# Moving 26 small DMAs of the prologue from SyncE's queue to ScalarE's, with a wait ahead of a GpSimd fill, in a convolution and attention kernel

## The chip, the cores and the metric

The kernel runs on one core of a Trainium2 chip. The metric is the device time of one launch in microseconds (us). The time before is 3476.94 us, the median of three runs (3476.88 to 3480.13).

## What is computed

The input is x, 8 images of 48 channels and 56 x 56 pixels. A layer norm over channels and a relu are followed by 25 multiplicative updates of a non-negative matrix factorization with grouped 3 x 3 convolutions; then come a pointwise MLP, a linear attention over pixels and a quantized feed-forward layer. The change touches only what stands ahead of the 25 updates:

```python
w = jnp.abs(weight)
w = w / (w.sum(axis=(1, 2, 3), keepdims=True) + EPS)
...
h0 = jnp.full((N, O, H, W), 1.0 / O, dtype=x.dtype)
def body(i, h):
    recon = conv_transpose2d(h, w, padding, groups)
    ratio = x / (recon + EPS)
    h = h * conv2d(ratio, w, padding, groups)
    h = h / (h.sum(axis=1, keepdims=True) + EPS)
...
x_norm = layernorm_cf(x, ln1_w, ln1_b)
x = x + nnmf_conv2d(jax.nn.relu(x_norm), w_nnmf)
```

## The kernel before

The program is written engine by engine, each engine with its own list of instructions in program order, joined by semaphores. It has three parts with barriers between them: `prepare` (the prologue, with the first of the 25 updates), `iterate` (the other 24, in a loop over images) and `layers` (the rest).

An image lies in SBUF as 96 partitions (8 rows of 12 channels of a group) by 4 groups by 392 (7 blocks of 8 rows, 56 columns); 24 partitions more hold the halo rows. A convolution is then one matrix product for each group and column tap with a band matrix of 120 x 96: the filter taps, set along a diagonal. Each matrix product is done in three parts with float32r operands (high and low halves).

What happens in `prepare`, by engine:

- SyncE (SP) brings in the raw filter `w_raw` (line 187), and brings x over in two steps: `move(i)` (line 195) rearranges a group of images from DRAM to DRAM (eight DMAs), `load(i)` (line 203) waits for them and loads the group to `xn` (four DMAs for an image). The groups are image 0, image 1, images 2 and 3, images 4 to 7. Between them SP makes the band matrices: once VectorE has sorted the weights (semaphore `kinds_ready`), six DMAs write them to a scratch in DRAM (line 212), and once these have landed (`w_out`), twenty DMAs bring the pieces of the diagonal to the tiles `newton` and `guess` (line 226), which are lent for it; they count up `band_in`. Later SP issues the halo copies (lines 118 and 119).
- VectorE (DVE) normalizes the filter (lines 474 to 478) and sorts it into `ratio`, also lent: three copies from `w_raw` (line 486, the transposed filter), and three from TensorE's transposes in PSUM (line 489).
- GpSimd (POOL) fills constants: the two band tiles with zeros (line 257), ones, biases (line 268), `h` with 1/48 (lines 272 to 275), the sides of the ratio tiles (line 279), and, once `w_out` is complete, the halos of `ratio` (line 282). `fills` counts these.
- ScalarE (ACT) issues 16 parameter DMAs (line 390), loads its table (line 391), copies the ones (line 393), then waits for all fills, copies `h` (line 397), and enters the steps: square of an image (line 421), its standard deviation (lines 404 to 408), in step 1 the high parts of the band matrices (line 440, which waits for `band_in`).
- TensorE (PE) transposes the filter (line 319), sums channels (line 325, mean and variance), and runs the filters (line 109).

The steps are a pipeline over images written out by hand: in step s image s has its mean taken, image s-1 its variance and relu, image s-2 its reciprocal sum, and so on up to image s-6. In step 1 the band matrices are split and the first filter pass runs.

Of the kernel before, what the change touches and what calls it, by code (L numbers as in the profile page):

```python
# [13 lines left out]
CG = CHANNELS // GROUPS  # L14
ROWS = 8
BLOCKS = SIDE // ROWS
CORE = ROWS * CG
TOP, BOTTOM = CORE, CORE + CG
# [4 lines left out]
TAPS = 3  # L23
# [4 lines left out]
CONV, TRANSPOSED = 0, 1  # L28
# [64 lines left out]
def rows_of(tile):  # L93
    return tile.rearrange("p g (b w) -> p (g b) w", w=SIDE)
# [27 lines left out]
def prepare(nc, sem, T, x_dram, ln1_w, ln1_b, w_nnmf, x_scratch, w_scratch):  # L122
# [11 lines left out]
    band = [T["newton"], T["guess"]]  # L134
    band = [b[:].rearrange("p g n -> p (g n)")[:, 0:GROUPS * TAPS * CORE].rearrange("p (t m) -> p t m", m=CORE)
            for b in band]
    by_kind = ratio[0:CG, :, :, :].rearrange("p a g n -> p a (g n)")[:, :, 0:TAPS * GROUPS * TAPS * CG]
    by_kind = by_kind.rearrange("p a (y t m) -> p a y t m", y=TAPS, m=CG)
# [17 lines left out]
    params_in, w_in, w_out, band_in = sem("params_in"), sem("w_in"), sem("w_out"), sem("band_in")  # L156
    ones_ready, ones_copied, eye_ready, bias_ready, fills = sem("ones_ready"), sem("ones_copied"), sem("eye_ready"), sem("bias_ready"), sem("fills")
    band_zero = sem("band_zero")
# [25 lines left out]
    with nc.Block() as block:  # L184
        @block.sync
        def _(sp):
            sp.dma_start(w_raw[:], w_nnmf.rearrange("(g o) i y x -> o g (i y x)", g=GROUPS)).then_inc(w_in, 16)

            x_rows = x_dram.rearrange("n c (b r) w -> r (n c) b w", r=ROWS)
            moved_rows = x_scratch.rearrange("r n g c (b w) -> r (n g c) b w", w=SIDE)  # L190

            def move(i):
                first, last = X_GROUPS[i]
                for r in range(ROWS):
                    sp.dma_start(moved_rows[r, first * CHANNELS:last * CHANNELS],
                                 x_rows[r, first * CHANNELS:last * CHANNELS]).then_inc(x_moved[i], 16)

            def load(i):
                first, last = X_GROUPS[i]
                sp.wait_ge(x_moved[i], 16 * ROWS)  # L200
                for n in range(first, last):
                    for g in range(GROUPS):
                        sp.dma_start(xn[:, n, g, :], x_scratch[:, n, g]).then_inc(x_in[i], 16)

            move(0)


            sp.wait_ge(kinds_ready, 6)
            for kind in (CONV, TRANSPOSED):
                for dy in range(TAPS):  # L210
                    at = dy if kind == CONV else TAPS - 1 - dy
                    sp.dma_start(w_scratch[kind, at], by_kind[:, kind, dy]).then_inc(w_out, 16)
            move(1)
            load(0)
            sp.wait_ge(band_zero, 2)
            sp.wait_ge(w_out, 16 * 2 * TAPS)
            for kind in (CONV, TRANSPOSED):
                for j in range(ROWS):
                    cols = slice(j * CG, (j + 1) * CG)
                    pieces = [((j - 1) * CG, 0, 3)]  # L220
                    if j == 0:
                        pieces = [(TOP, 0, 1), (0, 1, 3)]
                    if j == ROWS - 1:
                        pieces = [((j - 1) * CG, 0, 2), (BOTTOM, 2, 3)]
                    for at, dy0, dy1 in pieces:
                        sp.dma_start(band[kind][at:at + (dy1 - dy0) * CG, :, cols],
                                     w_scratch[kind, dy0:dy1].rearrange("y c t m -> (y c) t m")).then_inc(band_in, 16)
            load(1)
            for i in range(2, len(X_GROUPS)):
                move(i)  # L230
                load(i)

            for step in range(STEPS):
                if (n := image(step, LAG_RATIO)) is not None:
                    sp.wait_ge(S["ratio_ready"], n + 1)
                    halos(sp, ratio[:, n % 2], ratio_halo[n % 2])
                if (n := image(step, LAG_NORM)) is not None:
                    sp.wait_ge(S["h_ready"], n + 1)
                    halos(sp, h[:, n], h_halo)
            sp.wait_ge(h_halo, 32 * IMAGES)  # L240

        @block.gpsimd
        def _(pool):
            done = [0]

            def filled(ins):

                done[0] += 1
                ins.then_inc(fills, 1)
                pool.wait_ge(fills, done[0])  # L250

            filled(pool.memset(eye[:], 0.0))
            pool.affine_select(out=eye[:], in_=eye[:], compare_op=ALU.not_equal, fill=1.0, base=0,
                               pattern=[[-1, CG]], channel_multiplier=1).then_inc(eye_ready, 1)
            pool.wait_ge(eye_ready, 1)
            for kind in (CONV, TRANSPOSED):
                pool.memset(band[kind], 0.0).then_inc(band_zero, 1)
                pool.wait_ge(band_zero, kind + 1)

            filled(pool.memset(ones_row[:], 1.0))  # L260
            cells = ones_row[:].rearrange("p (r c) -> p r c", c=CG)
            filled(pool.affine_select(out=cells, in_=cells, compare_op=ALU.is_ge, fill=0.0, base=0,
                                      pattern=[[-CG, ROWS], [0, CG]], channel_multiplier=1))
            pool.affine_select(out=cells, in_=cells, compare_op=ALU.is_ge, fill=0.0, base=CG - 1,
                               pattern=[[CG, ROWS], [0, CG]], channel_multiplier=-1).then_inc(ones_ready, 1)
            pool.wait_ge(ones_ready, 1)
            for n, value in enumerate((EPS_LN_CF, EPS_NMF, float(np.log(KAPPA)))):
                pool.memset(bias[:, n:n + 1], value).then_inc(bias_ready, 1)
                pool.wait_ge(bias_ready, n + 1)

            planes = h[:].rearrange("p n g (b w) -> p (n g) b w", w=SIDE)
            filled(pool.memset(h[:], 1.0 / CHANNELS))
            filled(pool.memset(planes[TOP:HALOED, :, BLOCKS - 1, :], 0.0))
            filled(pool.memset(planes[TOP:BOTTOM, :, 0, :], 0.0))
            filled(pool.memset(planes[TOP:BOTTOM, :, BLOCKS - 1, :], 1.0 / CHANNELS))

            for tile in (ratio_hi, ratio_lo):
                sides = tile[:].rearrange("p a b w -> p (a b) w")[:, :, 0:PADDED:PADDED - 1]
                filled(pool.memset(sides.bitcast(F32), 0.0))

            pool.wait_ge(w_out, 16 * 2 * TAPS)
            filled(pool.memset(T["ratio"][TOP:HALOED], 0.0))

            pool.wait_ge(S["first_h_hi"], 1)
            pool.tensor_tensor(ratio_lo[:, 0, :, 1:1 + SIDE], rows_of(h[:, 0]), ratio_hi[:, 0, :, 1:1 + SIDE].bitcast(F32),
                               ALU.subtract).then_inc(S["first_h_lo"], 1)
            for step in range(STEPS):
                if (n := image(step, LAG_GUESS)) is not None:
                    pool.wait_ge(S["first_rinv_step"], 4)
                    pool.wait_ge(x_done, n + 1)  # L290
                    if n >= 1:
                        pool.wait_ge(S["ratio_ready"], n)
                    pool.tensor_tensor(guess, xn[:, n], rinv, ALU.mult).then_inc(S["guess_ready"], 1)
                if (n := image(step, LAG_REC)) is not None:

                    pool.wait_ge(rec_step, 2 * n + 2)
                    pool.tensor_tensor(image_of(n), image_of(n), over_groups(rec), ALU.mult).then_inc(x_done, 1)
                if (n := image(step, LAG_UPDATE)) is not None:

                    pool.wait_ge(S["u_ready"], 2 * n + 2)  # L300
                    if n >= 1:
                        pool.wait_ge(S["group_step"], 2 * n)
                    pool.tensor_tensor(pair_sum[:], half(h[0:CORE, n], 0), half(h[0:CORE, n], 1), ALU.add)\
                        .then_inc(S["group_step"], 1)
                    pool.wait_ge(S["group_step"], 2 * n + 1)
                    if n >= 1:
                        pool.wait_ge(S["sum_lo_ready"], n)
                    pool.tensor_tensor(group_sum, pair_sum[:, 0], pair_sum[:, 1], ALU.add).then_inc(S["group_step"], 1)
# [76 lines left out]
        def _(act):  # L385
# [5 lines left out]
            act.preload_act_table_set("natural_log_exp_and_others")  # L391
            act.wait_ge(ones_ready, 1)
            act.activation(ones_r[:], ones_row[:], ACT.Copy).then_inc(ones_copied, 1)
            act.wait_ge(bias_ready, 3)
            act.wait_ge(params_in, 16 * 2 * ROWS)
            act.wait_ge(fills, FILLS)
# [1091 lines left out]
```

## Time and profile before

| | us |
|---|---|
| median of three runs | 3476.94 |
| profiled execution, its own time | 3490.29 |
| its span in the trace | 3488.6 |
| TensorE matmuls busy | 3216.7 (92%) |
| VectorE busy | 2930.6 (84%) |
| ScalarE busy | 1966.1 (56%) |
| GpSimd busy | 1747.1 (50%) |

The span runs from the first instruction to the last in one profiled execution; the time of that execution is 1.7 us above its span. The profiled execution is 13.35 us above the median of the runs. In the page, PE stands for TensorE's matmuls, DVE for VectorE, ACT for ScalarE, POOL for GpSimd, and SPq and ACTq for the queues of SyncE and ScalarE, where a DMA's duration is that of its issue, not of its transfer. A busy share says how long an engine had an instruction in it, not which wait ended last in a stage; for the prologue that is read from timelines.

### The profile page before, as it was taken

Reading aid. Unit: us, or ns where it says so; the run is one execution under the profiler, and the core shown is the slowest. Engines: PE = TensorE matmul, PEld = TensorE weight load, DVE = VectorE, ACT = ScalarE, POOL = GpSimd, SP = SyncE. Lnnn points to the kernel's source line nnn. Section 1 sums busy time; section 2 is a strip of 40 time slices with the busy share of each in tenths; the row PEclk is TensorE's granted clock in tenths of the full one; section 3 lists DMA queues with packets and bytes.
Section 4 is the critical chain, followed back from the end, with each engine's and each line's share of the span. In section 5 each row is a group of like instructions: output and inputs, shape, how many; then the busy total and the mean of one; then the engine's idle time right before and its main releaser. Section 6 shows DMA issues by size and latency. Waiting matters only on the chain. (4 is left out here: it accounts for less than half of the span.)

```text
span 3488.6 us, 46685 instructions
## 1 busy us (share of the span) xinstructions
PE 3216.7 (92%) x16286; PEld 2631.3 (75%) x16286; DVE 2930.6 (84%) x3230; ACT 1966.1 (56%) x2430; POOL 1747.1 (50%) x810
## 2 busy tenths in 40 slices
PE   3766999999999999999999999999999995888886
PEld 2445888888888888888888888888888883544452
DVE  3874999999999999999999999999999996476663
ACT  2524555555555555555555555555555552797783
POOL 2653555555555555555555555555555553333330
PEclk8878999999999999999999999999999997999995
DMA  5100111111111111111111111111111114110200
GB/s 92 32 14 9 20 20 18 20 19 19 19 18 20 19 19 19 18 19 19 19 19 18 19 19 19 19 18 19 19 19 19 18 27 81 28 28 14 41 14 14
DMA packets 88109, 80.74 MB, mean 23 GB/s; under 512 B 43062, under 2 KB 86910, under 8 KB 86910
## 3 DMA queue, kind: packets, MB, share of 16 engines
q1 hardware_dynamic: 87102, 80.15, 14.9%
q8 instruction: 25, 0.41, 0.0%
q14 instruction: 22, 0.18, 0.0%
q10 hardware_dynamic: 960, 0.00, 0.0%
HBM read 19.85 MB, written 14.49 MB: 10 GB/s over the span
## 5 line engine op out<-in xcount | busy, mean ns | idle before, releaser
L782 POOL TENSOR_TENSOR h_lo<-h,h_hi 120x1568 fp32r<-120x1568 f32 x192 | 635.5, 3310 | 1171.5 <-DVE group_sum L732 1142.7
L665 ACT ACTIVATE rinv<-banks,bias 96x784 f32<-96x784 f32 x384 | 350.4, 913 | 1112.9 <-PE banks L109 1095.1
L109 PE MATMUL banks<-ratio_hi,taps_hi 120*96 120x392 f32 x2412 | 843.1, 350 | 16.8 <-DVE ratio_lo L560 8.4
L109 PE MATMUL banks<-ratio_lo,taps_hi 120*96 120x392 f32 x2412 | 840.8, 349 | 0.0
L109 PE MATMUL banks<-ratio_hi,taps_lo 120*96 120x392 f32 x2412 | 839.1, 348 | 0.0
L109 PE MATMUL banks<-h_hi,taps_hi 120*96 120x392 f32 x2304 | 800.2, 347 | 22.9 <-POOL h_lo L782 13.1
L109 PE MATMUL banks<-h_hi,taps_lo 120*96 120x392 f32 x2304 | 799.3, 347 | 0.0
L109 PE MATMUL banks<-h_lo,taps_hi 120*96 120x392 f32 x2304 | 797.5, 346 | 0.0
L792 POOL TENSOR_TENSOR ratio_lo<-ratio,ratio_hi 120x1568 fp32r<-120x1568 f32 x192 | 633.1, 3298 | 0.6 <-ACT ratio_hi L701 0.6
L762 DVE TENSOR_TENSOR h<-h,snorm 96x1568 f32<-96x1568 f32 x192 | 568.8, 2962 | 0.1
L713 DVE SCALAR_TENSOR_TENSOR banks<-banks,rinv 96x784 f32<-96x784 f32 x384 | 374.5, 975 | 180.9 <-ACT rinv L668 180.9
L109 PEld LDWEIGHTS banks<-ratio_hi,taps_hi 120*96 120x96 f32 x2412 | 393.2, 163 | 92.1 <-issue 11.3
L109 PEld LDWEIGHTS banks<-ratio_lo,taps_hi 120*96 120x96 f32 x2412 | 393.0, 163 | 54.2
L109 PEld LDWEIGHTS banks<-ratio_hi,taps_lo 120*96 120x96 f32 x2412 | 394.4, 164 | 51.0 <-issue 0.5
L109 PEld LDWEIGHTS banks<-h_hi,taps_hi 120*96 120x96 f32 x2304 | 373.4, 162 | 74.6 <-issue 24.1
L109 PEld LDWEIGHTS banks<-h_lo,taps_hi 120*96 120x96 f32 x2304 | 373.8, 162 | 52.1
L109 PEld LDWEIGHTS banks<-h_hi,taps_lo 120*96 120x96 f32 x2304 | 374.3, 162 | 50.5
L716 DVE SCALAR_TENSOR_TENSOR banks<-banks,rinv 96x784 f32<-96x784 f32 x384 | 375.9, 979 | 13.2
L757 DVE TENSOR_TENSOR h<-banks,h 96x784 f32<-96x784 f32 x384 | 354.0, 960 | 4.6 <-PE banks L109 4.5
L751 DVE TENSOR_TENSOR ratio<-banks,xn 96x784 f32<-96x784 f32 x384 | 353.5, 960 | 0.0
L668 ACT ACTIVATE rinv<-rinv 96x784 f32<-96x784 f32 x384 | 330.3, 860 | 12.2
L679 ACT ACTIVATE h_hi<-h 120x1568 fp32r<-120x1568 f32 x192 | 287.9, 1500 | 7.0 <-PEq L184 7.0
(202 smaller groups left out, 3635.0 us busy)
## 6 DMA issues: line engine op xcount, KB each, us to landing
ratio<-ratio SPq DMA_DIRECT2D x400, 63.0 KB
h<-h SPq DMA_DIRECT2D x384, 63.0 KB
xn<-x_scratch SPq DMA_DIRECT2D x32, 147.0 KB
h_scratch<-h SPq DMA_DIRECT2D x64, 73.5 KB
x_in<-in_x SPq DMA_DIRECT2D x8, 588.0 KB, 9.7
h_in<-h_scratch SPq DMA_DIRECT2D x8, 588.0 KB, 13.1
out<-result SPq DMA_DIRECT2D x8, 588.0 KB, 6.3
x_scratch<-in_x SPq DMA_DIRECT2D x8, 294.0 KB, 6.6
```

The source lines that it names most:

```text
L109: last = pe.matmul(out, T[taps][:, kind, t, :], v[:, g * BLOCKS:(g + 1) * BLOCKS, at:at + SIDE], start=(n == 0), stop=(n == 3 * TAPS - 1))
L665: act.activation(half(rinv, k), bank_half(RECON, k), ACT.Ln, bias=bias[:, 1:2])\
L668: act.activation(half(rinv, k), half(rinv, k), ACT.Exp, scale=-1.0).then_inc(S["rinv_ready"], 1)
L679: act.activation(h_hi[:, n % 2, :, 1:1 + SIDE], rows_of(h[:, n]), ACT.Copy).then_inc(S["h_hi_ready"], 1)
L713: dve.scalar_tensor_tensor(bank_half(RECON, k), bank_half(RECON, k), EPS_NMF, half(rinv, k), ALU.add, ALU.mult).then_inc(S["product_ready" ...
L716: dve.scalar_tensor_tensor(bank_half(RECON, k), bank_half(RECON, k), 2.0, half(rinv, k), ALU.subtract, ALU.mult, reverse0=True).then_inc(S ...
L751: dve.tensor_tensor(half(ratio[0:CORE, n % 2], k), bank_half(RECON, k), half(xn[:, n], k), ALU.mult)\
L757: dve.tensor_tensor(half(h[0:CORE, n], k), bank_half(UPDATE, k), half(h[0:CORE, n], k), ALU.mult)\
L762: dve.tensor_tensor(h[0:CORE, n], h[0:CORE, n], snorm[:].unsqueeze(1).to_broadcast([CORE, GROUPS, BW]), ALU.mult).then_inc(S["h_ready"], 1)
L782: pool.tensor_tensor(h_lo[:, n % 2, :, 1:1 + SIDE], rows_of(h[:, n]), h_hi[:, n % 2, :, 1:1 + SIDE].bitcast(F32), ALU.subtract).then_inc(S ...
L792: pool.tensor_tensor(ratio_lo[:, n % 2, :, 1:1 + SIDE], rows_of(ratio[:, n % 2]), ratio_hi[:, n % 2, :, 1:1 + SIDE].bitcast(F32), ALU.subt ...
```

## The change

The six scratch writes and the twenty band pieces, with the waits ahead of them, move from SP's list to ScalarE's, where they stand between the copy of the ones and the copy of `h`. GpSimd waits, ahead of its fill of `h`, until VectorE has made all six sorting copies. Nothing is added or removed besides that wait. The whole diff:

```diff
@@ sync @@
             move(0)
 
 
-            sp.wait_ge(kinds_ready, 6)
-            for kind in (CONV, TRANSPOSED):
-                for dy in range(TAPS):
-                    at = dy if kind == CONV else TAPS - 1 - dy
-                    sp.dma_start(w_scratch[kind, at], by_kind[:, kind, dy]).then_inc(w_out, 16)
             move(1)
             load(0)
-            sp.wait_ge(band_zero, 2)
-            sp.wait_ge(w_out, 16 * 2 * TAPS)
-            for kind in (CONV, TRANSPOSED):
-                for j in range(ROWS):
...
-                    for at, dy0, dy1 in pieces:
-                        sp.dma_start(band[kind][at:at + (dy1 - dy0) * CG, :, cols],
-                                     w_scratch[kind, dy0:dy1].rearrange("y c t m -> (y c) t m")).then_inc(band_in, 16)
             load(1)
@@ gpsimd @@
+            pool.wait_ge(kinds_ready, 2 * TAPS)
             planes = h[:].rearrange("p n g (b w) -> p (n g) b w", w=SIDE)
             filled(pool.memset(h[:], 1.0 / CHANNELS))
@@ scalar @@
             act.activation(ones_r[:], ones_row[:], ACT.Copy).then_inc(ones_copied, 1)
+            act.wait_ge(kinds_ready, 6)
+            for kind in (CONV, TRANSPOSED):
+                for dy in range(TAPS):
+                    at = dy if kind == CONV else TAPS - 1 - dy
+                    act.dma_start(w_scratch[kind, at], by_kind[:, kind, dy]).then_inc(w_out, 16)
+            act.wait_ge(band_zero, 2)
+            act.wait_ge(w_out, 16 * 2 * TAPS)
+            for kind in (CONV, TRANSPOSED):
+                for j in range(ROWS):
...
+                    for at, dy0, dy1 in pieces:
+                        act.dma_start(band[kind][at:at + (dy1 - dy0) * CG, :, cols],
+                                      w_scratch[kind, dy0:dy1].rearrange("y c t m -> (y c) t m")).then_inc(band_in, 16)
             act.wait_ge(bias_ready, 3)
```

On SP's queue, the rows from the first DMA to the load of images 2 and 3 stood in this order before (`newton` and `guess` are the band tiles, `xn` is x in SBUF, `x_scratch` its rearranged copy in DRAM):

```order
L187 DMA w_raw<-in_L_conv_w_nnmf 12x4x108
L195 DMA x_scratch<-in_x 336x56 x8
L212 DMA w_scratch<-ratio 12x144 [waits kinds_ready]
L212 DMA w_scratch<-ratio 12x144 x5
L195 DMA x_scratch<-in_x 336x56 x8
L203 DMA xn<-x_scratch 96x1x392 [waits x_moved0]
L203 DMA xn<-x_scratch 96x1x392 x3
L226 DMA newton<-w_scratch 12x12x12 [waits w_out,band_zero]
...
L226 DMA guess<-w_scratch 12x12x12
L203 DMA xn<-x_scratch 96x1x392 [waits x_moved1]
L203 DMA xn<-x_scratch 96x1x392 x3
L195 DMA x_scratch<-in_x 672x56 x8
```

and now:

```order
L187 DMA w_raw<-in_L_conv_w_nnmf 12x4x108
L195 DMA x_scratch<-in_x 336x56 x16
L203 DMA xn<-x_scratch 96x1x392 [waits x_moved0]
L203 DMA xn<-x_scratch 96x1x392 x3
L203 DMA xn<-x_scratch 96x1x392 [waits x_moved1]
L203 DMA xn<-x_scratch 96x1x392 x3
L195 DMA x_scratch<-in_x 672x56 x8
L203 DMA xn<-x_scratch 96x1x392 [waits x_moved2]
```

SP no longer waits for `kinds_ready` or `w_out`, and all of x stands one after the other. On ScalarE, the rows from the table load to the first variance now read so (its line 405 is line 404 of before, 398 is 397, 422 is 421); before, the row of `ratio_hi` followed that of `ones_r`:

```order
L374 ACT_TABLE_LOAD
L376 ACTIVATE ones_r<-ones_row 96x96 [waits ones_ready]
L381 DMA w_scratch<-ratio 12x144 [waits kinds_ready]
L381 DMA w_scratch<-ratio 12x144 x5
L393 DMA newton<-w_scratch 12x12x12 [waits w_out,band_zero]
...
L393 DMA guess<-w_scratch 12x12x12
L398 ACTIVATE ratio_hi<-h 120x28x56 [waits fills,params_in,bias_ready]
L422 ACTIVATE ln_square<-xn 96x1568 [waits centred]
L405 ACTIVATE ln_scalars<-banks,bias 96x392 [waits var_ready]
```

ScalarE's first computation on an image now stands behind 26 DMAs of its own queue and the wait for the scratch.

## Rows read from the trace of the kernel before

**Rows 1.** The page's first part: busy us, share of the span, instructions.

```profile
PE 3216.7 (92%) x16286; PEld 2631.3 (75%) x16286; DVE 2930.6 (84%) x3230; ACT 1966.1 (56%) x2430; POOL 1747.1 (50%) x810
```

**Rows 2.** Timeline of VectorE: start us, duration us, instruction, [idle before, releaser].

```profile
5.07 12.35 DVE L486 COPY ratio<-w_raw 12x144 f32<-12x144 f32 x3
17.35 0.65 DVE L489 COPY ratio<-banks 12x144 f32<-12x144 f32 x3
```

**Rows 3.** Timeline of GpSimd.

```profile
5.08 10.56 POOL L272 MEMSET h<- 120x12544 f32 x1
...
21.46 2.71 POOL L282 MEMSET ratio<- 24x3136 f32 x1 [0.22 <-DMA w_scratch<-ratio]
```

**Rows 4.** Line 486: durations ns (min/median/max), first and last start us.

```profile
L486 DVE COPY ratio<-w_raw x3: 158/1692/10649, 5.1 to 15.7; 12x144 f32<-12x144 f32 x3
```

**Rows 5.** Timeline of SP's queue (durations are those of the issue).

```profile
1.32 5.21 SPq L195 DMA_DIRECT2D x_scratch<-in_x  x8
18.03 2.35 SPq L212 DMA_DIRECT2D w_scratch<-ratio  x6
20.42 5.08 SPq L195 DMA_DIRECT2D x_scratch<-in_x  x8
25.55 2.88 SPq L203 DMA_DIRECT2D xn<-x_scratch  x4
28.55 8.05 SPq L226 DMA_DIRECT2D newton<-w_scratch  x10
36.65 7.96 SPq L226 DMA_DIRECT2D guess<-w_scratch  x10
44.65 2.75 SPq L203 DMA_DIRECT2D xn<-x_scratch  x4
47.44 7.22 SPq L195 DMA_DIRECT2D x_scratch<-in_x  x8
58.67 5.54 SPq L203 DMA_DIRECT2D xn<-x_scratch  x8
64.27 13.64 SPq L195 DMA_DIRECT2D x_scratch<-in_x  x8
```

**Rows 6.** Timeline of TensorE's channel sums.

```profile
31.84 5.19 PE L325 MATMUL banks<-xn,ones_row 96*96 96x392 f32 x8 [25.61 <-DMA xn<-x_scratch]
51.40 5.54 PE L325 MATMUL banks<-xn,ones_row 96*96 96x392 f32 x8 [14.36 <-DMA xn<-x_scratch]
...
88.80 2.80 PE L325 MATMUL banks<-xn,ones_row 96*96 96x392 f32 x8
99.03 5.54 PE L325 MATMUL banks<-xn,ones_row 96*96 96x392 f32 x8 [7.44 <-DMA xn<-x_scratch]
```

**Rows 7.** Timeline of ScalarE.

```profile
10.65 0.28 ACT L393 ACTIVATE ones_r<-ones_row 96x96 fp32r<-96x96 f32 x1
...
38.89 1.51 ACT L421 ACTIVATE ln_square<-xn 96x1568 f32<-96x1568 f32 x1 [13.09 <-DVE xn L500]
59.73 0.58 ACT L404 ACTIVATE ln_scalars<-banks,bias 96x392 f32<-96x392 f32 x1 [19.34 <-PE banks L325]
```

**Rows 8.** Timeline of VectorE at image 4.

```profile
97.22 1.78 DVE L496 SCALAR_TENSOR_TENSOR ratio<-newton,guess 96x1568 f32<-96x1568 f32 x1
104.61 1.79 DVE L500 SCALAR_TENSOR_TENSOR xn<-banks,xn 96x1568 f32<-96x1568 f32 x1 [5.61 <-PE banks L325]
```

**Rows 9.** DMA issues by line, ns: parameters beside SP's moves, then alone; moves; band pieces.

```profile
L390 ACTq DMA_DIRECT2D ln_w<-in_L_conv_ln_w x8: 321/618/637, 0.8 to 4.6; - x8
L390 ACTq DMA_DIRECT2D ln_b<-in_L_conv_ln_b x6: 391/391/615, 6.6 to 8.9; - x6
L195 SPq DMA_DIRECT2D x_scratch<-in_x x8: 602/612/628, 1.3 to 5.9; - x8
L226 SPq DMA_DIRECT2D newton<-w_scratch x10: 757/757/827, 28.6 to 35.8; - x10
```

**Rows 10.** The window of the band pieces: us, TensorE's granted clock, DMA share, GB/s.

```profile
28.50:44.60 16.10, 0.86 0.35 45
```

More of the change, by code:

```diff
@@ L205, in _ @@
             move(0)
-            sp.wait_ge(kinds_ready, 6)
-            for kind in (CONV, TRANSPOSED):
-                for dy in range(TAPS):
-                    at = dy if kind == CONV else TAPS - 1 - dy
-                    sp.dma_start(w_scratch[kind, at], by_kind[:, kind, dy]).then_inc(w_out, 16)
             move(1)
             load(0)
-            sp.wait_ge(band_zero, 2)
-            sp.wait_ge(w_out, 16 * 2 * TAPS)
-            for kind in (CONV, TRANSPOSED):
-                for j in range(ROWS):
[L219 to L224, printed above, removed]
-                    for at, dy0, dy1 in pieces:
-                        sp.dma_start(band[kind][at:at + (dy1 - dy0) * CG, :, cols],
-                                     w_scratch[kind, dy0:dy1].rearrange("y c t m -> (y c) t m")).then_inc(band_in, 16)
             load(1)
@@ L393, in _ @@
             act.activation(ones_r[:], ones_row[:], ACT.Copy).then_inc(ones_copied, 1)
+            act.wait_ge(kinds_ready, 6)
[7 more added lines that the diff above has]
+                for j in range(ROWS):
+                    cols = slice(j * CG, (j + 1) * CG)
+                    pieces = [((j - 1) * CG, 0, 3)]
+                    if j == 0:
+                        pieces = [(TOP, 0, 1), (0, 1, 3)]
+                    if j == ROWS - 1:
+                        pieces = [((j - 1) * CG, 0, 2), (BOTTOM, 2, 3)]
+                    for at, dy0, dy1 in pieces:
+                        act.dma_start(band[kind][at:at + (dy1 - dy0) * CG, :, cols],
+                                     w_scratch[kind, dy0:dy1].rearrange("y c t m -> (y c) t m")).then_inc(band_in, 16)
             act.wait_ge(bias_ready, 3)
```

## The prediction

> **What bounds the kernel now.** I read the page's engine shares first. PE is busy 92% of the span [rows 1]: the 25 iterations are matmul-bound, and the change doesn't touch them. What it can win lies in the prologue, which ends in a barrier, so a prologue that is d us shorter makes the kernel d us shorter. Then I read the timelines of the first 105 us, engine by engine, for what is late there.
>
> VectorE's three copies that sort the weights last 12.35 us together, the three after them 0.65 us [rows 2]. GpSimd's fill of h starts at 5.08, 0.01 us after the first copy, and lasts 10.56 us [rows 3]; the shortest of the slow copies took 158 ns, the longest 10,649 ns [rows 4], just the length of that fill. So the copies stand behind the fill.
>
> SP waits for these copies: its queue is empty from 6.53 to 18.03, then holds, in order, six scratch writes, the move of image 1, the load of image 0, twenty band pieces (28.55 to 44.61), and only at 47.44 the move of images 2 and 3 [rows 5]. The band pieces stand ahead of the load of image 1. PE therefore starts image 0 at 31.84 and image 1 at 51.40, and waits once more, 7.44 us, for image 4 at 99.03 [rows 6]. ScalarE starts image 0's standard deviation at 59.73 after 19.34 us of idleness [rows 7], and the first filter pass follows from there. VectorE stands 5.61 us before image 4 [rows 8]. The prologue is bound by its transfers until about 104 us, and by the engines' chain from there.
>
> **The change part by part.** All times below are on the profiled execution (3490.29 us), 13.35 us above the median of 3476.94; differences are taken over to the median unchanged.
>
> *GpSimd's wait.* The sorting copies run before the fill: from 5.07, three at 0.16 to 0.23 us; the transposes allow the other three at about 6.3, which take 0.65 [rows 2, 4]. The weights are sorted at 7.0 instead of 18.0. The fill starts at 7.0, 1.9 us later. Behind it on GpSimd are five small fills and the fill of ratio's halos, which ended at 24.17 and had to wait for the scratch writes by 0.22 [rows 3]; now they end at about 25.9. Who waits for them is ScalarE's copy of h, which will be later than that anyway (below). Cost: nothing, under the cover of ScalarE's queue; without the cover 1.8 us.
>
> *SP's queue.* SP loses 2.35 us of scratch writes, 11.5 us of waiting for them and 16.0 us of band pieces [rows 5]. It issues w_raw, move 0 (to 6.53), move 1 (5.1 us, to 11.6), load 0 (2.9, to 14.5), load 1 (2.8, to 17.3), and move 2 at 17.4 instead of 47.44: all of x goes 30 us earlier, if nothing slows it. Image 0 lands 3.4 us behind its load's issue, as before (28.43 to 31.84), at 18; image 1 at 21. Image 4 would be in at 99.03 - 30 = 69.
>
> *ScalarE's queue.* Now the 26 DMAs are on an engine that also computes, in front of the copy of h and the square of image 0. Two prices are unknown: what a DMA costs on ScalarE, and what two queues that issue together cost each other. For the first the nearest row is ScalarE's own: 391 ns for a parameter load while SP is silent [rows 9]; the same engine takes 618 ns each while SP issues moves at 612 ns. SP isn't slowed by that (5.21 us for 8 moves, 5.08 alone [rows 5]), so the pair goes at 0.65 us, the pace of the slower one, not at the sum of 0.42 + 0.64 = 1.06. At least 0.41 us of the smaller are hidden. So a band piece (0.757 us, 0.80 with its gap [rows 5, 9]) beside a load (0.69) costs between 0.80 (the slower) and 0.80 + 0.69 - 0.41 = 1.08, and beside a move of two images (7.22/8 = 0.90) between 0.90 and 1.29. I take the middle, 0.94 and 1.10, since one pair of rows can't tell a fixed saving from full hiding.
>
> The sum: six parameter loads now go beside move 1, at 0.65 instead of 0.42: ScalarE's table load starts at 10.5, and ones_r ends at 12.1 (10.93 before [rows 7]). Six scratch writes beside loads, 0.69 each: 16.2. They land 1.1 us behind the last issue, as before (20.38 to GpSimd's release at 21.46 [rows 3, 5]): 17.3. Eight band pieces beside move 2: 8 x 1.10, to 26.1. SP then waits for its own move as before (54.66 to 58.67, 4.0 us [rows 5]), in which five pieces go at 0.80: 30.1. Seven beside load 2 at 0.94: **ScalarE is free at 36.7** (34.1 by the lower prices, 39.3 by the upper). Copy of h 1.5 us, square of image 0 1.4 us: 39.6. PE was idle since about 28.5, and sums the variance at its slow pace, 5.2 us, as in the row at 31.84, not the 2.8 of a busy stretch [rows 6]: 44.9. Then ScalarE's line 404 at 45.0 instead of 59.73: **14.7 us earlier**, and everything behind it (band pieces landed by about 41, splits, first filter pass, images 1 to 3) keeps its distances.
>
> *The wait for image 4.* PE is through with the work before it at 91.6 [rows 6], now 91.6 - 14.7 = 76.9. SP is held up by the shared issue: load 1 a little, move 2 by 8 x 0.2, load 2 by 7 x 0.25, in all about 4 us, so image 4 is in at 73. The wait goes. VectorE then starts it right after the first ratio (ended 99.0, next started at 104.61 [rows 8]): **5.6 us more**. What is late next is VectorE's own order of work, which is dense behind image 4.
>
> Sum: 14.7 + 5.6 = 20.3 us; 3476.9 - 20.3 = **3456.6 us**. With the ends of the issue price: 17.7 to 22.9.
>
> A rule that speaks against this, from the Trainium skill, page Perfetto Trace Analysis, section "DMA Instruction — HWDGE (DVE, Sync)": the block that generates descriptors is shared by the two issuing sequencers and locked by one DMA at a time. The pacing of ScalarE by SP [rows 9] looks like it, and that the sum of the two isn't paid says that a part of each issue lies outside the lock. Taken as serial in full, it is rival C.
>
> **The rivals.**
> B: the queues don't slow each other for longer DMAs. ScalarE's scratch writes end at 13.3, bands go from 14.4 to 30.4, which is 6.3 before the forecast's 36.7: line 404 comes 21.0 us earlier, with the 5.6 it is 26.6, and the time 3450.3 us. Against it stands the 618 against 391 ns [rows 9]. Chance 0.10.
> C: issues are serial: 8 x 1.70 to 30.9, five to 34.9, seven x 1.49 to 45.3: 8.6 us behind the forecast, 11.7 gained: 3465.2. Against it: the parameter loads didn't pay the sum [rows 9]. Chance 0.08.
> D: the transfers themselves collide. The band pieces kept the DMA engines 0.35 busy for 16.1 us [rows 10], 5.6 us in full. Put wholly on x, with the 7 us that the upper issue prices would cost SP, image 4 is in at 69 + 12.6 = 81.6, and the gain is 99.0 - 81.6 = 17.4: 3459.5. The Trainium skill, page "DMA: Bandwidth & Descriptors", section "Issuing engines are not separate DMA queues", has both queues on the same 16 engines; by that rule this is the bound to look for. Chance 0.05.
> F: the edit doesn't free the copies. Then weights are sorted at 18.0, scratch writes go beside move 2 (to 23.4, landed 24.5), five bands by 28.6, eight beside load 2 by 36.1, and the last seven beside move 3 (13.64/8 = 1.70 us each [rows 5], some 1.9 paired) by 49.4: 12.7 us behind the forecast, 3469.3. For it would be copies that are slow of themselves; the 158 ns and the same length as the fill speak against it [rows 3, 4]. Chance 0.03.
> E, the slower side: ScalarE's sequencer is caught behind SP's large moves for all twenty pieces, each at 1.70 + 0.80 = 2.5 us: free at 17.3 + 50 = 67.3 instead of 36.7, 30.6 later, so 10.3 slower than now: 3487.2. It decides from a mean price of (57.0 - 17.3)/20 = 1.98 us per piece, where all 20.3 are gone. Against it: SP comes to move 3 only when load 2 is out. Chance 0.03, and 0.03 more for a wait further down that takes the gain back to within the noise.
>
> **How the numbers follow.** The forecast has the other 0.68. The range of 3448 to 3466 takes in A's ends, B, C and D, with 2 us at the low end for the scatter of the runs (3476.88 to 3480.13); F, E and the given-back case are outside. 0.2% is 7 us, about what a measurement of this kernel can tell from no change: A, B, C, D and F are faster by more than that (0.94), 0.03 same, 0.03 slower.
>
> **What would show it.** Right: sorting copies below 0.3 us each at 5 to 7 us; move 2 on SP at about 17.4; twenty band pieces on ScalarE's queue from about 17 to 37, dearer where SP issues too; line 405 (404 before) at about 45; no wait for image 4 on PE. Wrong: copies still 10 us (F); a band piece at 1.5 us or more beside loads (C), or 0.76 throughout (B); PE waiting for image 4 (D); ScalarE's copy of h later than 57 (E), or the first filter pass 15 us earlier and the iterations' start not.

## The result and the profile after

The changed kernel takes 3468.11 us, median of nine runs (3466.5 to 3469.95), against 3477.97 for the kernel before (nine runs, 3476.72 to 3480.13): ratio 0.9971, interval 0.9962 to 0.9979. It is 9.9 us faster; 20.3 were forecast. But the traced execution of it took 3468.55 us, right at its median, and that is 21.7 us below the traced execution of the kernel before (3490.29). Trace against trace the forecast's sum comes out; median against median half is missing. The explanation has to account for both.

Line numbers of the kernel after differ a little: 487 and 490 are the sorting copies, 393 the band pieces, 405 the first standard deviation, 308 the channel sums, 501 the centring of an image, 714 the first row of the 24 updates in `iterate`. The timeline of the changed kernel, VectorE first, then GpSimd:

```profile
4.88 0.67 DVE L487 COPY ratio<-w_raw 12x144 f32<-12x144 f32 x3
6.08 0.72 DVE L490 COPY ratio<-banks 12x144 f32<-12x144 f32 x3 [0.53 <-PE banks L302]
...
6.92 10.56 POOL L255 MEMSET h<- 120x12544 f32 x1 [1.34 <-DVE ratio L490]
```

The copies that took 12.35 us [rows 2] take 0.67, and the fill [rows 3] waits 1.34 us for them. SP's queue and ScalarE's:

```profile
1.31 10.52 SPq L195 DMA_DIRECT2D x_scratch<-in_x  x16
11.88 5.63 SPq L203 DMA_DIRECT2D xn<-x_scratch  x8
17.55 7.68 SPq L195 DMA_DIRECT2D x_scratch<-in_x  x8
29.26 5.79 SPq L203 DMA_DIRECT2D xn<-x_scratch  x8
...
10.69 1.85 ACTq L381 DMA_DIRECT2D w_scratch<-ratio  x3
12.56 1.57 ACTq L381 DMA_DIRECT2D w_scratch<-ratio  x3
17.29 8.85 ACTq L393 DMA_DIRECT2D newton<-w_scratch  x10
26.17 8.09 ACTq L393 DMA_DIRECT2D guess<-w_scratch  x10
34.39 1.51 ACT L398 ACTIVATE ratio_hi<-h 120x1568 fp32r<-120x1568 f32 x1 [22.20 <-issue]
35.80 1.49 ACT L422 ACTIVATE ln_square<-xn 96x1568 f32<-96x1568 f32 x1
42.88 0.58 ACT L405 ACTIVATE ln_scalars<-banks,bias 96x392 f32<-96x392 f32 x1 [5.58 <-PE banks L308]
```

SP's move of images 2 and 3 starts at 17.55 instead of 47.44 [rows 5]. ScalarE is busy issuing until 34.3 (36.7 was forecast; 34.1 with the lower prices), and line 405 comes 16.9 us earlier than [rows 7]. TensorE's sum of image 4, VectorE's centring of it, and the loop's first row:

```profile
73.02 5.43 PE L308 MATMUL banks<-xn,ones_row 96*96 96x392 f32 x16
83.07 7.20 PE L308 MATMUL banks<-xn,ones_row 96*96 96x392 f32 x16 [1.75 <-ACT xn L459]
...
81.44 1.78 DVE L497 SCALAR_TENSOR_TENSOR ratio<-newton,guess 96x1568 f32<-96x1568 f32 x1
83.15 1.78 DVE L501 SCALAR_TENSOR_TENSOR xn<-banks,xn 96x1568 f32<-96x1568 f32 x1
...
267.19 0.98 DVE L714 SCALAR_TENSOR_TENSOR banks<-banks,rinv 96x784 f32<-96x784 f32 x1 [16.43 <-ACT rinv L669]
```

The wait for image 4 [rows 6, 8] is gone: sums run through, and VectorE centres image 4 as soon as the ratio is done. In the traced kernel before, the loop's first row started at 288.40; now at 267.19, 21.2 us earlier. The rest of the program lasted 3200.2 us there and 3199.6 here. So nothing is lost behind the prologue, and the missing 12 us can't be found by comparing these two traces. They must lie in what the untraced executions of the kernel before did.

### The profile page after: what moved, and what is told of

The parts are those of the page before. It is cut to its first block and busy times, and to the rows that moved or that the text cites. A ratio compares the mean times of both kernels' runs of the same rounds, so it can differ in the third digit from the quotient of the medians.

```text
span 3466.8 us, 46686 instructions
## 1 busy us (share of the span) xinstructions
PE 3217.2 (93%) x16286; PEld 2638.8 (76%) x16286; DVE 2922.3 (84%) x3230; ACT 1966.2 (57%) x2430; POOL 1749.2 (50%) x810
```

## The experiments

Two theories stood against each other. R: the kernel before has a race between VectorE's copies and GpSimd's fill (ready at 5.07 and 5.08 in the trace), which the copies win in most executions and lost in the traced one. N: the copies are always late before, and the changed kernel loses half its gain in executions that were not traced.

**The kernel before, traced once more.** No edit.

> The kernel before, unchanged, profiled once more. The trace of before was of an execution of 3490.3 us, 12.3 above the median of nine runs (3477.97). Theory R (a race): VectorE's first sorting copy and GpSimd's fill of h became ready 0.01 us apart; in most executions the copies come first, the scratch writes go some 11 us earlier, and the time is 3478; only when the fill comes first is it 3490. R expects times of 3477 to 3480, and in a trace of such an execution sorting copies below 1 us each, scratch writes on SP at 6 to 8 us and the loop's first VectorE row (line 713) at 276 to 278 instead of 288.4. Theory N (the copies are always late in the kernel before, and the changed kernel loses half its gain somewhere in executions that were not traced): copies of 10 us again, the loop's first row at 288, whatever the time.

Measured: 3477.84 us, but the twelve executions fall in two groups, nine at 3475.5 to 3478.5 and three at 3488.5 to 3489.4. The trace, VectorE, GpSimd, SP, ScalarE, VectorE:

```profile
4.87 0.68 DVE L486 COPY ratio<-w_raw 12x144 f32<-12x144 f32 x3
...
5.64 10.56 POOL L272 MEMSET h<- 120x12544 f32 x1
...
6.82 2.35 SPq L212 DMA_DIRECT2D w_scratch<-ratio  x6
...
48.22 0.58 ACT L404 ACTIVATE ln_scalars<-banks,bias 96x392 f32<-96x392 f32 x1 [19.07 <-PE banks L325]
...
93.68 1.79 DVE L500 SCALAR_TENSOR_TENSOR xn<-banks,xn 96x1568 f32<-96x1568 f32 x1 [6.11 <-PE banks L325]
277.03 0.98 DVE L713 SCALAR_TENSOR_TENSOR banks<-banks,rinv 96x784 f32<-96x784 f32 x1 [16.45 <-ACT rinv L668]
```

Here the copies come first, 0.68 us in all, the fill comes second, and the scratch goes at 6.82 instead of 18.03 [rows 5]; the loop starts 11.4 us earlier than in the first trace, and the rest lasts 3199.8 us. It is the same program in another order of events. Over all comparisons the kernel before was timed 101 times: 66 executions took 3475.5 to 3482.2 us, 35 took 3487.0 to 3494.4, none between. The share of the upper group varied: none of the nine executions behind the result above, 15 of 29 in the last comparison. That an untraced execution of a group had the order of events of the traced one is read from its time.

**GpSimd's wait alone.**

```diff
+            pool.wait_ge(kinds_ready, 2 * TAPS)
             filled(pool.memset(h[:], 1.0 / CHANNELS))
```

> The kernel before with GpSimd's wait alone; the 26 DMAs stay on SP. R: the wait only makes sure of what mostly happens anyway, so 3476 to 3480, no difference from before beyond 2 us. N: the copies are freed, the scratch goes 11 us earlier and with it image 0, the pieces and image 1: 3465 to 3469.

Measured: 3477.86 us, all twelve executions between 3476.3 and 3480.4. No gain against the median, as R has it, but the upper group is gone. N falls: the copies took 0.68 us in this trace, and the time stayed.

**The queue alone.** The changed kernel without that line.

> The changed kernel without GpSimd's wait: the 26 DMAs on ScalarE alone. R: the copies mostly win by themselves, so 3466 to 3470 like the changed kernel, with single executions some 8 to 13 us longer where the fill comes first. N: copies late, scratch at 18, pieces beside the large moves: 3476 to 3482.

Measured: 3469.28 us (3467.5 to 3469.8, eight executions). The queue alone makes nearly the whole gain: 8.7 us below the median of before (3477.97), where the changed kernel gained 9.9. R also had single longer executions here; none of the eight was longer, while 11 of the 31 of the kernel before in the same comparison were in the upper group. Whether the moved DMAs make the late order rarer, or eight were too few, is not shown.

**The copies made to lose, in the kernel before.**

```diff
             dve.wait_ge(w_ready, 1)
+            for _ in range(3):
+                after(w_step, dve.memset(snorm[:], 0.0))
```

> The kernel before with three clears of an unused tile (96 x 392) on VectorE ahead of the sorting copies, about 1 us, so that GpSimd's fill always comes first. R: each run at 3488 to 3492, the time of the traced execution, 10 to 13 us above before, though only about 1 us of work on an idle engine was added. N: 3477 to 3480, since the copies were late already.

Measured: 3489.08 us, twelve executions of twelve at 3487.5 to 3492.2. VectorE, GpSimd and the loop's start:

```profile
6.47 11.42 DVE L488 COPY ratio<-w_raw 12x144 f32<-12x144 f32 x3
...
5.54 10.56 POOL L272 MEMSET h<- 120x12544 f32 x1
...
286.80 0.98 DVE L715 SCALAR_TENSOR_TENSOR banks<-banks,rinv 96x784 f32<-96x784 f32 x1 [16.47 <-ACT rinv L670]
```

1.4 us of clears ahead of the copies cost 11 us: the copies stand behind the fill until 17.9. That is the order of the first trace, produced at will.

**The same clears with ScalarE's queue, without and with the wait.**

> The 26 DMAs on ScalarE, no wait of GpSimd's, and the three clears on VectorE that make the sorting copies lose against the fill. If the wait insures the changed kernel against this order: weights sorted at 18, scratch writes landed at about 26 beside move 2, pieces to about 43, line 404 at 52 instead of 42.1: 3476 to 3481, 8 to 12 above the queue alone (3469.3). If ScalarE's queue hides it: 3467 to 3471.

Measured: 3478.01 us (3476.2 to 3479.5); scratch writes at 18.49, pieces from 25.69 to 43.33, line 404 at 51.99.

> The changed kernel, with its wait, and the same three clears: VectorE reaches the copies 1.5 us later, but the fill can't pass them. If the wait does its work: 3467 to 3471, like the changed kernel; fills 1 to 1.5 us later under ScalarE's queue. If not: 3476 to 3481 like the kernel without the wait.

Measured: 3468.88 us (3467.9 to 3471.8); copies at 6.46, 0.67 us, the fill at 7.89. The wait is worth 9 us when the copies come late, and nothing when they come early.

**What the 9.9 us consist of.** Four variants move parts of the prologue; two of them ran twice. Theory S has the gain from two terms: ScalarE is free earlier, which sets line 405 and the first filter pass, and the wait for image 4 goes. Theory T has line 405 alone set the length of the prologue.

> The kernel before with GpSimd's wait, all DMAs on SP, the load of image 1 moved ahead of the twenty pieces. S: line 405 comes some 13 us earlier (34 to 36), the high parts at about 39, but images 2 to 7 go out no earlier, so PE waits 18 to 20 us for image 4 and all is given back: 3475 to 3480. Theory T (line 405 alone sets the length of the prologue): 3463 to 3467.

Measured: 3476.52 us (3474.8 to 3478.5). Line 405 at 36.88, 11.4 us earlier than with the wait alone (48.26) and 0.9 later than the latest expected; then TensorE's sums of images 2 and 4:

```profile
55.46 5.54 PE L326 MATMUL banks<-xn,ones_row 96*96 96x392 f32 x8 [2.90 <-DMA xn<-x_scratch]
...
86.04 5.54 PE L326 MATMUL banks<-xn,ones_row 96*96 96x392 f32 x8 [11.48 <-DMA xn<-x_scratch]
```

Image 4 is waited for 11.5 us, where 18 to 20 were expected, and image 2 for 2.9, which the expectation did not have. The loop starts at 275.46, only 1.6 us earlier than with the wait alone (277.05), so nearly all is given back: T falls. Putting line 405 forward is worth little while SP still issues all 91 DMAs (the raw filter, 64 for x, 26 for the bands) one after the other.

```diff
-X_GROUPS = ((0, 1), (1, 2), (2, 4), (4, 8))
+X_GROUPS = ((0, 1), (1, 2), (2, 4), (4, 6), (6, 8))
```

> The kernel before with GpSimd's wait, all DMAs on SP in the old order, and the last group of images split in two. S: line 405 stays at 48.3; PE's 7.2 us of waiting for image 4 goes: the 5.4 us in which VectorE stood are won: 3471 to 3474. If image 4's wait was covered: 3476 to 3480.

Measured: 3475.65 us, a miss. The trace (an execution of 3473.39) has no wait for image 4 and the loop's start 5.3 us earlier than with the wait alone (271.76 against 277.05), but four of ten executions took 3478.7 to 3479.3.

> The wait with the split load once more. It gave 3475.65 where 3471 to 3474 was expected, in two clusters, six executions at 3473.3 to 3476.1 and four at 3478.7 to 3479.3. If the clusters are a second order of events in the prologue, both come again, with 3 to 5 us between them, and a trace from the upper one shows where; if they were scatter, one cluster at 3473 to 3476.

Measured: 3475.07 us (3474.1 to 3476.5, one cluster), the loop's start at 273.81. So the split wins 2 to 3 us in the median, not 5.4. The upper cluster didn't come again; what made it stays open. The two traces centre image 4 at 87.69 and 88.06 and start the loop 2.0 us apart. One of these 2.0 us arises in one filter pass: TensorE had stood idle for 8.6 and 8.4 us, started at a granted clock of 0.50 (the lower level, 1.2 GHz) in both, and came to the upper level (2.4 GHz) at 132.4 in the one and at 135.0 in the other, so the pass took 6.43 and 7.42 us with the same work.

> The changed kernel with the last five of the twenty band pieces back on SP, in the stretch in which SP waits for its own move of images 2 and 3 (4.0 us in the changed kernel's trace). Theory S (against a like execution of before, the changed kernel gains 5.3 us by ScalarE's free time, which sets line 405, and 4.5 to 6 by image 4's wait): ScalarE is free 4 us earlier, at 30.3, line 405 at 38.9 instead of 42.9, images unchanged: 3463 to 3466. If ScalarE's queue doesn't set line 405: 3467 to 3470 as the changed kernel.

Measured: 3464.91 us (3462.3 to 3467.6). ScalarE starts the copy of h at 29.34 instead of 34.39, line 405's counterpart at 37.88 instead of 42.88, the loop at 262.90 instead of 267.19. So ScalarE's free time sets line 405 us for us; of the 5.0 us there, 4.3 arrive at the loop and 3.2 in the median.

> The changed kernel with the ten pieces of the second band matrix on SP behind the load of image 1, the other ten on ScalarE, and the last group of images (4 to 7) moved and loaded as two groups of two (two semaphores that carried nothing else are dropped for it). S: ScalarE is free at 25.9, when the fills end, line 405 at 35.5, 7.4 us earlier than in the changed kernel, and image 4 is in at 64, before it is wanted: 3459 to 3463. With SP's ten pieces image 4 would be late without the split. If the images' transfers bound the rest: 3465 or more.

Measured: 3460.29 us (3459.6 to 3463.8), ratio to before 0.9938 (0.9917 to 0.9960); the executions of before in it are of both groups. Line 405's counterpart came at 33.71, 1.8 us earlier than expected.

> The halves with the split load once more, for an interval: 3459 to 3464 (3459.58 to 3463.79 before).

Measured: 3459.78 us (3455.8 to 3461.2), ratio 0.9934 (0.9913 to 0.9955), again against both groups. ScalarE issues only while it would wait for the fills anyway:

```profile
16.40 8.64 ACTq L408 DMA_DIRECT2D newton<-w_scratch  x10
25.91 1.51 ACT L413 ACTIVATE ratio_hi<-h 120x1568 fp32r<-120x1568 f32 x1 [13.78 <-POOL ratio L279]
32.57 0.58 ACT L420 ACTIVATE ln_scalars<-banks,bias 96x392 f32<-96x392 f32 x1 [3.75 <-PE banks L322]
```

The idle time before the copy of h is again ended by GpSimd's last fill, as it was before the change. This version beats both kernels: 18 us below the lower group of before, 8 below the changed kernel. It joins two edits, the halves and the split load; no run has the halves without the split, so how the 8 us divide between them is not shown.

## Why the prediction was wrong

*The step that failed* is the sentence on the base: the profiled execution stood 13.35 us above the median, and "differences are taken over to the median unchanged". The trace was of one order of events and the median of another. GpSimd's wait was credited with sorting the weights at 7.0 instead of 18.0. That is true against the trace, but in two executions out of three of the kernel before they were sorted by 6.8 anyway. 11.4 us of the forecast gain were already in the base. The 13.35 us were on the table and should have been a question: which work takes 13 us more here? The two rows at 5.07 and 5.08, with a 10.56 us penalty between them, pointed to the answer. None of the rivals held it: F asked whether the edit frees the copies, not whether they were free already. That F's 3469.3 lies near the measured time is a coincidence, since the copies were freed.

*The rest, against an execution of the same order.* With the clears in both kernels, VectorE comes late to the copies; before, they then stand behind the fill, and in the changed kernel the wait still lets them go first. The times are 3489.08 and 3468.88, 20.2 us, where 20.3 were forecast from a trace of the late order: 11.1 by the queue (to 3478.01) and 9.1 by the wait. With the copies early in both, from the traces, the loop starts at 277.03 and 267.19, 9.8 us. Line 405 comes 5.3 us earlier (48.22 and 42.88), but only 4.35 are left when image 2 is centred (66.88 and 62.53); 6.2 come by the wait for image 4, and 0.7 are given back behind it.

*That 20.3 met the trace is in part luck.* From the first trace to that of the changed kernel the loop came 21.2 us earlier. Line 404 gave 16.9, where 14.7 were forecast. "Everything behind it keeps its distances" did not hold: of the 16.9, 15.8 are left when image 2 is centred (78.31 and 62.53). The first filter pass, 8.25 us before, took 9.32. TensorE had stood idle for 7.44 us ahead of it in both traces and started at a granted clock of 0.50 (1.2 GHz). Before, the pass began at 67.14 and the clock rose to 2.4 GHz at about 70.5; in the changed kernel the pass began at 50.28 and the clock rose at about 56.3. In the early trace of before the pass took 8.34 us, so the same loss of 1.0 us turned the 5.3 us above into 4.35. Why the clock rose later is not shown.

*ScalarE's queue.* The mechanism was right, the price mis-sized: 14.7 us were forecast for line 404, and trace against trace it was 16.9. In the changed kernel's trace the issues on ScalarE by line:

```profile
L393 ACTq DMA_DIRECT2D newton<-w_scratch x10: 767/779/1202, 17.3 to 25.4; - x10
...
L381 ACTq DMA_DIRECT2D w_scratch<-ratio x6: 385/576/662, 10.7 to 13.5; - x6
```

A band piece took 779 ns in the median of the first ten and 768 in that of the other ten, against 757 alone on SP [rows 9]: nearly its own pace and not the middle that I took. The twenty took 17.0 us, where the lower prices give 16.8 and SP alone had taken 16.1 [rows 5]; one piece of 1,202 ns makes up half of the difference. The six scratch writes took 576 ns in the median beside the end of move 1 and the loads, against 363 alone on SP; in the queue-alone kernel with the clears, where they stood beside move 2, 386. So the lower end was right, B was right on the price of a piece, C wrong. The Trainium skill, page Perfetto Trace Analysis, section "DMA Instruction — HWDGE (DVE, Sync)", says that the block which generates descriptors is locked for one DMA at a time. That would fit the slower scratch writes at 576 ns, but not those at 386, and it costs the pieces nearly nothing here; what slows a short DMA is not shown. Two errors ahead of the pieces cancel: the scratch writes started at 10.69, beside the table load and not behind the copy of the ones, and ended at 14.13 where 16.2 was forecast, and they took longer to land (the pieces started at 17.29, 3.2 us behind the last issue; 1.1 us was taken).

*The wait for image 4* went, and with it 5.7 us trace against trace (21.5 at the centring of image 4 less 15.8 at that of image 2), where 5.6 was taken. *SP's queue*: move 2 at 17.55, 17.4 forecast. D and E didn't occur: no wait for images 2 to 4, though the DMA engines were 0.85 busy in the stretch of the pieces, where they were 0.35 busy before [rows 10], and ScalarE was done before SP's largest moves began (35.09). In the queue-alone kernel with the clears the last ten pieces stood mostly beside these moves (from 35.48) and took 9.54 us together, 0.95 each, not E's 2.5. One reading of [rows 4] was off: 158 ns is the third copy of the late order, and in the changed kernel, undisturbed, the three took 269 to 273 ns each, not 160 to 230. The fill's delay was hidden as costed: GpSimd's last fill ended at 25.8, ScalarE came at 34.4.

## What to carry to other kernels

A profiled execution that lies clearly off the median of the runs is a finding, not an offset: look in it for two instructions that became ready within a few hundredths of a us of each other and lock one another out, follow both engines back to where they first met, and time the kernel often enough to see two groups. Force either order by a small delay before costing a change there. When DMAs are moved to a queue that also computes, give it only as many as fit into a wait that it has anyway, and see that the other queue doesn't become late in turn.

## What the hardware showed

VectorE and GpSimd can lock one another out. A copy that took 269 to 273 ns undisturbed, in the changed kernel, took 10,649 ns behind the fill [rows 4], the whole of it. The other way round, a select on GpSimd that began 0.01 us behind a multiply on VectorE took 0.75 us instead of 0.31. The Trainium skill, page "SBUF — State Buffer", section "Who interferes with whom", says that the pair of ports which the two share is locked for the whole instruction and that the order of issue decides who blocks. The forced order agrees (fill at 5.54, copy at 6.47, and the copy stood). In the first trace the copy's recorded start, 5.07, is 0.01 us ahead of the fill's, and it was still the copy that stood; so at that distance the recorded starts do not tell who came first.

What tips the order shows further back. Of the kernel before, the late order first, then the early one:

```profile
3.87 0.31 POOL L262 TENSOR_SCALAR_AFFINE_SELECT ones_row<-ones_row 96x96 f32<-96x96 f32 x1
3.94 0.27 DVE L476 TENSOR_SCALAR w_sum<-w_sum 12x4 f32<-12x4 f32 x1
4.25 0.31 POOL L264 TENSOR_SCALAR_AFFINE_SELECT ones_row<-ones_row 96x96 f32<-96x96 f32 x1
4.44 0.59 DVE L478 TENSOR_TENSOR w_raw<-w_raw,w_sum 12x432 f32<-12x432 f32 x1
...
3.84 0.16 DVE L476 TENSOR_SCALAR w_sum<-w_sum 12x4 f32<-12x4 f32 x1
4.24 0.60 DVE L478 TENSOR_TENSOR w_raw<-w_raw,w_sum 12x432 f32<-12x432 f32 x1
4.25 0.75 POOL L264 TENSOR_SCALAR_AFFINE_SELECT ones_row<-ones_row 96x96 f32<-96x96 f32 x1
```

The raw filter reached VectorE at 2.68 us in the late order and at 2.59 in the early one. In the late one VectorE's small addition (line 476) comes 0.07 us behind the start of the select of line 262 and takes 0.27 us instead of 0.16, and the multiply (line 478) comes behind the start of the next select (line 264), which takes 0.31; copy and fill then meet at 5.07 and 5.08. In the early one the addition comes 0.03 us ahead of the select of line 262, which starts at 3.87 there too, and the multiply 0.01 ahead of the next, which is stretched to 0.75; the fill starts at 5.64, 0.77 us behind the first copy. All 14 traces of this case go one of these two ways. Twelve have the filter at 2.58 to 2.60 and the second select at 0.75 to 0.76 us; the first trace and that with image 1 ahead of the pieces (filter at 2.63) have it at 0.31, and in the latter GpSimd's wait held the fill for 2.09 us and the copies, again at 5.07, took 0.68. That the filter's arrival decides the order in the untraced executions too is argued from this, not shown. Shown is that the clears, 1.4 us, tip it every time, and that the order is worth 11 us.
